# Earlier transposes at the batch boundaries, and a combining pass that is shared between TensorE and VectorE

## The diff under test

The transposes of an image's lower half read blocks 0 to 3 of `acc`. They no longer wait for all additions of the image but for all except the last four, which write blocks 4 to 7; as they overwrite the banks `PV`, they now wait for VectorE's last reads of these instead. The transposes of the upper half wait for all additions. In the combining pass the sums use four half banks in place of two, TensorE may be three sums ahead of VectorE, and in every second half VectorE adds the two blocks (`add_rows`, into a buffer in SBUF), so that TensorE has four transposes there in place of eight products.

```diff
+        SUM = XT + [ST[0][:, i * NB:(i + 1) * NB] for i in range(2)]
...
             def out_transpose(n, hf):
-                if hf == 0:
-                    wait(pe, s_acc, 2 + sums((n + 1) * 2 * UNITS))
+                wait(pe, s_acc, 2 + sums((n + 1) * 2 * UNITS) - (4 if hf == 0 else 0))
                 for c in range(2):
-                    if hf == 1:
+                    if hf == 0:
+                        wait(pe, s_nrm, (n + 1) * 2 * UNITS - 1 + c)
+                    else:
                         wait(pe, s_olo, n * 4 + c + 1)
...
                 if r == 0:
-                    wait(pe, s_acc, 2 + sums(B * 2 * UNITS))
+                    wait(pe, s_acc, 2 + sums(B * 2 * UNITS) - 4)
                 else:
                     wait(pe, s_olo, B * 4 - 4 + r)
+                if r == 2:
+                    wait(pe, s_acc, 2 + sums(B * 2 * UNITS))
...
             def combine(t):
                 b, half = t // 2, t % 2
-                wait(pe, t_c[b], 32)
-                wait(pe, t_ob, t - 1)
+                if half == 0:
+                    wait(pe, t_c[b], 32)
+                else:
+                    wait(pe, t_ya, b + 1)
+                wait(pe, t_ob, t - 3)
                 for i in range(4):
-                    o = XT[half][:, i * P:(i + 1) * P]
-                    at = slice((4 * half + i) * C, (4 * half + i + 1) * C)
-                    mm(o, y12[b][0][:, at], ident[:, :], True, False)
-                    last = mm(o, y12[b][1][:, at], ident[:, :], False, True)
+                    o = SUM[t % 4][:, i * P:(i + 1) * P]
+                    if half == 0:
+                        mm(o, y12[b][0][:, i * C:(i + 1) * C], ident[:, :], True, False)
+                        last = mm(o, y12[b][1][:, i * C:(i + 1) * C], ident[:, :], False, True)
+                    else:
+                        last = nc.tensor.transpose(o, xrow[b % XR][:, i, 0:C], ident[:, :])
...
+            def add_rows(b):
+                wait(dve, t_c[b], 32)
+                y1, y2 = (y[:, NB:2 * NB].rearrange("p (i c) -> p i c", c=C) for y in y12[b])
+                tt(xrow[b % XR][:, :, 0:C], y1, y2, ALU.add).then_inc(t_ya, 1)
...
-                tt(o, XT[half].rearrange("c (i p) -> c i p", i=4), o, ALU.add).then_inc(t_ob, 1)
+                tt(o, SUM[t % 4].rearrange("c (i p) -> c i p", i=4), o, ALU.add).then_inc(t_ob, 1)
...
-            for t in range(2 * B):
-                add_out(t)
+            for b in range(B):
+                add_rows(b)
+                add_out(2 * b)
+                add_out(2 * b + 1)
```

More of the change, by code:

```diff
@@ L371, in build @@
         t_c = [sem(f"t_c{b}") for b in range(B)]
+        t_ya = sem("t_ya")
         t_cs = sem("t_cs")
```

## The computation

```python
x = x + attention(layernorm_c(x))      # 8 heads, rotary, softmax, mix of heads, 1x1 conv, gate
t = to_tokens(x)                       # (B, 1024, 128)
ffn: for every token the two best of 8 experts,
     out = w1 * y[expert1] + w2 * y[expert2]
t = t + ffn(layernorm_t(t))
x = from_tokens(t, x)                  # back to (B, 128, 32, 32)
```

## Where the time went without the edit

| what | us |
|---|---|
| time, median of 3 runs (lowest to highest) | 2816.31 (2815.44 to 2818.32) |
| the profiled execution, its own time | 2815.42 |
| its span in the trace | 2813.6 |
| TensorE busy | 2718.6 (97%) |
| VectorE busy | 2279.7 (81%) |
| ScalarE busy | 1634.8 (58%) |
| GpSimd busy | 1255.5 (45%) |
| waits of TensorE's transposes (L851) for GpSimd's additions, 7 times | 10.2 |
| combining pass: first identity product to the end of the last addition | 2779.16 to 2810.57 |

### One profiled run, no edit

The page is one execution under the profiler, slowest core; times in us unless marked ns, Lnnn a source line. Parts: engine busy times, 40 slices in busy tenths (PEclk is TensorE's granted clock), DMA queues, the critical chain, the costliest instruction groups (busy, mean ns, idle before and its releaser), DMA issues.

```text
span 2813.6 us, 50908 instructions
## 1 busy us (share of the span) xinstructions
PE 2718.6 (97%) x19690; PEld 2550.3 (91%) x19690; DVE 2279.7 (81%) x3759; ACT 1634.8 (58%) x2650; POOL 1255.5 (45%) x946
## 2 busy tenths in 40 slices
PE   6999999999999999999999999999999999999996
PEld 5899989998999899998999899998999899988886
DVE  6788788878978888878888888878877898868664
ACT  3566546663666456663666466654665466667771
POOL 4144423545246513643245514652354524636773
PEclk9999999999999999999999999999999999999998
DMA  2655030102102021112111121203110200227885
GB/s 104 219 184 219 28 107 26 32 26 94 43 25 74 31 79 39 37 51 98 38 40 60 57 63 40 68 16 102 24 32 26 98 23 27 73 85 233 269 275 217
DMA packets 96343, 238.05 MB, mean 85 GB/s; under 512 B 19704, under 2 KB 24386, under 8 KB 96102
## 3 DMA queue, kind: packets, MB, share of 16 engines
q1 hardware_dynamic: 87014, 217.84, 23.8%
q0 software_dynamic: 9088, 16.94, 1.7%
HBM read 131.23 MB, written 105.30 MB: 84 GB/s over the span
## 4 chain that ended last, share of the span: by engine, by line
PE 79%; DVE 8%; ACT 5%; POOL 3%; issue 3%; DMA 1%; SPq 0%; POOLq 0%; DVEq 0%; ACTq 0%
PE PV L743 50%; PE ST L743 15%; PE MX L743 12%; POOL acc L640 1%; ACT qst L1200 1%; DVE E L1554 1%; ACT xr L1200 1%; ACT Eh L1200 1%; ACT E L1200 1%; DVE mcol L1589 1%; DVE E L1555 1%; DVE rt L1559 1%; PE PV L1126 1%; PE MX L994 1%; POOL rt L633 1%
## 5 line engine op out<-in xcount | busy, mean ns | idle before, releaser
L640 POOL TENSOR_TENSOR acc<-acc,tmp 128x256 f32<-128x256 f32 x448 | 706.4, 1577 | 1276.0 <-DVE tmp L1612 1274.0
L1200 ACT ACTIVATE Eh<-ST 128x1024 fp32r<-128x1024 f32 x512 | 525.1, 1026 | 673.3 <-PE ST L743 673.3
L743 PE MATMUL PV<-vh,Eh 128*128 128x258 f32 x4096 | 753.8, 286 | 0.0
L743 PE MATMUL PV<-vh,El 128*128 128x258 f32 x4096 | 745.8, 284 | 0.0
L743 PE MATMUL PV<-vl,Eh 128*128 128x256 f32 x4096 | 737.7, 281 | 4.4 <-DVE vl L1584 4.4
L1589 DVE TENSOR_REDUCE mcol<-MX 128x1 f32<-128x1024 f32 x512 | 624.4, 1220 | 122.6 <-PE MX L743 113.5
L743 PEld LDWEIGHTS PV<-vh,Eh 128*128 128x128 f32 x4096 | 615.8, 189 | 29.0 <-issue 6.7
L1598 DVE TENSOR_TENSOR El<-E,Eh 128x1024 fp32r<-128x1024 f32 x512 | 638.3, 1247 | 0.0
L743 PEld LDWEIGHTS PV<-vl,Eh 128*128 128x128 f32 x4096 | 600.3, 189 | 6.1 <-DVE vl L1584 6.1
L743 PEld LDWEIGHTS PV<-vh,El 128*128 128x128 f32 x4096 | 597.0, 189 | 0.3
L1200 ACT ACTIVATE E<-ST 128x1024 f32<-128x1024 f32 x512 | 522.1, 1020 | 0.0
(11 more groups left out here) (268 smaller groups left out, 3265.7 us busy)
## 6 DMA issues: line engine op xcount, KB each, us to landing
rows<-xr SPq DMA_DIRECT2D x68, 520.0 KB, 6.1
stk<-rt SPq DMA_DIRECT2D x64, 512.0 KB, 2.8
kst<-stk SPq DMA_DIRECT2D x192, 128.0 KB, 2.6
qst<-stk SPq DMA_DIRECT2D x192, 128.0 KB, 3.0
wt<-wall SPq DMA_DIRECT2D x39, 514.0 KB, 3.7
wt<-wall SPq DMA_DIRECT2D x39, 512.5 KB, 4.7
xrow<-rows SPq DMA_DIRECT2D x39, 260.0 KB, 3.6
xr<-in_x_dram SPq DMA_DIRECT2D x8, 512.0 KB, 3.6
```

The source lines that it names most:

```text
L640: nc.gpsimd.tensor_tensor(acc[:, ic, :], acc[:, ic, :], tmp[:, p, :], ALU.add).then_inc(s_acc, 1)
L743: return nc.tensor.matmul(o, w, m, start=start, stop=stop)
L1200: return nc.scalar.activation(o, i, func, **kw)
```

## Expected

The prediction took TensorE to bound the combining pass, with VectorE next and transfers close behind. It summed 5.3 us there and 1.5 us at seven image boundaries to 6.8 us, forecasting 2809.6 us, between 2806.5 and 2813.0.

## Measured

The kernel needs nearly the same time, 0.27% less.

The kernel runs in 2808.16 us (median of 7 runs, 2806.22 to 2810.06), and the kernel before beside it in 2816.31 us (7 runs, 2812.03 to 2818.32): a ratio of 0.9973 with a 95% interval of 0.9963 to 0.9982, 5.1 to 10.4 us. It is faster, by about 5 us or somewhat more.

What follows compares the result with a forecast made beforehand.

Steps and rivals of the forecast that it cites:

- TensorE bounds the pass: Combining pass before the change: TensorE needs 1.83 us per half image, while VectorE idles 0.69 us before each addition.
- VectorE is the next bound: Combining pass after the change: VectorE needs 2.8 us an image; its last addition ends near 2804.8, 5.8 us earlier.
- The transfers come close to being the limit: End of the combining pass: transfers without gaps would end near 2807 instead of 2813; 5.3 us taken for the pass.
- TensorE goes on about 1.1 us earlier at a boundary: Boundaries between images: earlier lower-half transposes, of which only 0.2 to 0.4 us can be won, seven times, 1.5 us in all.
- The slower way: Combining pass: TensorE's clock stays at 0.5, 4.6 us an image, time near 2824 us; chance of a slower kernel 0.04.
- The sum, 6.8 us: Whole kernel: total gain of 6.8 us, from 5.3 us in the combining pass and 1.5 us at the image boundaries.

## Review

### Why the prediction was right in its range and wrong in one of its terms

The kernel became faster by about 5 us (2816.33 to 2811.03 us in the larger of two comparisons, 2816.31 to 2808.16 in the first), and the main cause is that VectorE took over the addition of the two blocks in every second half image: with the combining pass changed alone the kernel took 2810.84 and 2810.43 us, against 2814.72 and 2816.33 for the kernel before, and the pass shrank from 39.3 us (first load issued to the end) to 34.5 or 34.6 us in all four traces that had the new pass with all its stores. With the four banks of the change but without VectorE's addition, one run took 2816.92 us, so the banks alone bring nothing; VectorE's addition with two banks was not tried.

**TensorE bounds the pass: right.** The prediction read this from TensorE's 1.83 us for half an image and VectorE's 0.69 us of idle time in front of each addition. With four half banks but all sums on TensorE, the additions still came every 1.78 us with the same 0.69 us in front, and the pass took 40.2 us. A bound by work isn't moved by more buffers.

**VectorE is the next bound, 2.8 us an image, the last addition 5.8 us earlier: right in kind, the gain sized too small.** An image took 2.6 us, as the addition of the two blocks advances the chain by 0.59 us and the two additions to the result by 2.0; recorded durations of 0.69 and 1.09 us overlap by nearly 0.1 us when VectorE runs without a gap. The stretch of additions went from 27.9 to 20.5 us, 7.3 us less. (The prediction's own terms, 16 x 1.09 + 7 x 0.63 us, add up to 21.9 us and thus to 6.0 us less; it rounded to 5.8.)

**The transfers come close to being the limit, 5.3 us are left of the pass: right, 0.6 us too high against the trace of before.** They are the limit at the end of the pass. The span now ends 5.3 us behind the last addition where it ended 3.0 us behind it, the transfers having averaged 407 GB/s during the additions, and with half of the stores taken away it ended 2.4 us behind it; the pass then took 32.0 us. About 2.5 us of VectorE's gain went to the transfers, and 4.7 us remained. The Trainium skill, page "DMA: Bandwidth & Descriptors", section "Where 436 GB/s comes from", puts the ceiling of the ports between SBUF and the transfers at 435 GB/s; the slices of 400 to 430 GB/s are just under it. The same section says that for transfers between memory and SBUF the memory's 358 GB/s bind first; here the measurement decides otherwise: with one core at work, loads and stores together averaged 407 GB/s over the 20.6 us of the additions.

**TensorE goes on about 1.1 us earlier at a boundary, and 0.2 to 0.4 us of it can be won, seven times, 1.5 us in all: this step failed.** The term of 1.5 us was nearly nothing. With the earlier transposes alone the kernel took 2816.06 us against 2814.72, a ratio of 1.0006 (0.9997 to 1.0015), and the whole change was no faster than the pass alone (2811.03 and 2810.43 us). Over the seven boundaries the five traces with earlier transposes gained 0.3 to 0.7 us on the trace before, and the two with the pass alone 0.0 and 0.3 us, so that some tenths of a microsecond at most are left. TensorE did go on 1.3 us earlier at the second boundary, and at first the 0.2 to 0.4 us were won indeed: VectorE reached the sums of the convolution, for which it had waited, 0.37 us earlier. The prediction followed the gain only to this point. Two microseconds on, VectorE's scaling of the attention's gate (128x512, in place) took 1.00 us where it had taken 0.64. It ended 0.28 us behind an addition of GpSimd, in both kernels and at all seven boundaries. GpSimd works there on a rotation that the change does not bring forward: its addition kept the old lead. So VectorE came earlier and was held for as much longer. A second scaling of the same size for each image starts ahead of GpSimd's instruction, a multiplication, by 0.18 us; it took 0.40 us in both kernels, and the multiplication 1.38 to 1.41 us where most others of its kind took 1.28 to 1.32. The Trainium skill, page "SBUF — State Buffer", section "Who interferes with whom", describes such a hold: VectorE in a two-port mode and GpSimd share a pair of ports, the one that issues first has it for its whole instruction, and the other "fully blocks"; a `tensor_scalar`, as the scaling is, can enter such a mode. The traces agree in the fixed 0.28 us and in the order of the two cases; that the ports are the cause was not tested. Nor was it tried whether the lead would have lived on without this hold.

**The slower way, a clock that stays low because TensorE pauses: it did not come.** In the first trace of the whole change the clock stood at 0.5 for 4.8 us behind the first product and at 1.0 from there to the last addition; from the first addition to the last it was 0.98 on average. The clock counts otherwise here. With the old pass, it stood at 0.5 for some 3 us behind the first product in one trace and for 5.7 us in another, and the pass took 39.3 and 40.6 us. With the new pass it took 34.5 to 34.6 us each time, with 3.8 to 4.8 us at 0.5; that the transfers, which end it, even this out is likely but was not tested by itself. In the pass the change is therefore worth 4.7 to 6 us, depending on the run that it is compared with.

**The sum, 6.8 us, and the medians, 8.15 us in the first comparison and 5.3 us in the second.** The first trace of the whole change won 3.3 us in its first 85 us, where no instruction was changed: TensorE's clock averaged 0.90 there between 40 and 50 us, and 0.59 in the kernel before. A second trace of the same program had 0.60 there and a lead of 0.2 us. Of the 9.2 us between the first two traces, these are 3.3 us and the pass 4.7; the last 1.2 us came in between, where the two traces with the pass alone gained 0.9 and 0.7 us as well, so most of this is not the transposes' either. The mean clock of a whole execution had a median of 0.994 over the seven runs of the first comparison, and of 0.992 over the eleven of the second. The sum thus lies near the medians partly by luck: a pass taken 0.6 us too high and 1.5 us at the boundaries that hardly came stand against a faster clock in the first comparison.

### What to carry to other kernels

Where one engine bounds a stage and another idles a fixed time in front of every step, shift work between them until the idle time is gone; more buffers alone changed nothing here (2816.92 us). Work out the third limit before counting the gain: here the transfers took 2.5 of the 7.3 us.

A wait in a table of waits is not a gain. Follow what the freed engine does next, past the first instruction that profits, to the next one that depends on an engine whose pace is unchanged; and when single microseconds are at stake, subtract the lead that the new trace has already where no line differs.

### What the runs showed of the hardware

- VectorE's scaling of 128x512 in place took 0.40 to 0.41 us where it began 0.18 us ahead of GpSimd's instruction. Where it began behind that of GpSimd, an addition, it ended 0.28 to 0.29 us behind that one's end, whether it had begun 0.36 us earlier or not.
- Loads and stores together moved 407 GB/s for one core on average over 20.6 us, with slices of up to 430.
- On this chip a product of f32 blocks of 128x128 is recorded as two matrix instructions and a transpose as one: 64 records of products in 7.31 us for 32 products, and 112 transposes as 112 records. So a half image has 4 records by transposes and 16 by sums; the four took 0.5 us to the start of the next sum, the sixteen 1.83 us.
- Two traces of one program differed by 3.1 us at 85 us of 2804 and 2807: in the ten microseconds from 40 us on, one had a mean clock of 0.90 and the other of 0.60.
